# A transformer block's cross-attention: another order of outputs, scores and maxima, and a fold of full height

**Profiler page.** How to read it: one execution, slowest core, us unless ns; L and a number is a source line. 1 busy time by engine, 2 the same in 40 slices (tenths; PEclk the granted TensorE clock), 3 DMA queues, 4 the chain that set the end, 5 groups by cost and what they waited for, 6 DMA issues and landing times. The chain is left out here.

```text
span 2773.8 us, 39325 instructions
## 1 busy us (share of the span) xinstructions
PE 2406.0 (87%) x13204; PEld 1459.9 (53%) x13204; DVE 1658.6 (60%) x1892; ACT 1220.3 (44%) x1263; POOL 1657.8 (60%) x708
## 2 busy tenths in 40 slices
PE   2279999999999999999999999868649998488899
PEld 2144444444444444444444444358536665387788
DVE  4355766666657666667666666256348777666322
ACT  2224544444444444445444444333226665333554
POOL 0037888878878878878888788723115665423111
PEclk9979999999999999999999999979669999798899
DMA  3401112121111111111121211164134555463000
GB/s 116 155 35 47 58 50 76 42 63 62 42 65 61 49 58 61 50 59 59 50 76 42 62 64 43 32 198 136 42 141 149 174 172 161 141 161 76 15 17 29
DMA packets 142551, 221.15 MB, mean 80 GB/s; under 512 B 45068, under 2 KB 100252, under 8 KB 142504
## 3 DMA queue, kind: packets, MB, share of 16 engines
q1 hardware_dynamic: 142504, 220.55, 25.0%
HBM read 119.88 MB, written 49.25 MB: 61 GB/s over the span
## 5 line engine op out<-in xcount | busy, mean ns | idle before, releaser
L798 POOL TENSOR_TENSOR sums<-sums,probs 128x1024 f32<-128x1024 f32 x384 | 995.6, 2593 | 264.1 <-ACT probs L632 245.7
L708 DVE TENSOR_REDUCE maxima<-tops 128x2 f32<-128x1024 f32 x512 | 625.5, 1222 | 295.6 <-PE tops L570 295.6
L632 ACT ACTIVATE probs<-scores 128x2048 f32<-128x2048 f32 x256 | 480.8, 1878 | 411.5 <-PE scores L590 350.1
L602 PE MATMUL o_ps<-probs,v_tokens 128*64 128x512 f32 x2048 | 492.5, 602 | 0.0
L570 PE MATMUL tops<-k_hi,q_hi 64*128 64x512 f32 x1024 | 258.7, 502 | 57.4 <-DVE maxima L708 55.7
L602 PEld LDWEIGHTS o_ps<-probs,v_tokens 128*64 128x64 f32 x2048 | 129.9, 136 | 225.2 <-issue 206.6
L570 PEld LDWEIGHTS tops<-k_hi,q_hi 64*128 64x128 f32 x1024 | 96.5, 185 | 228.2 <-issue 125.3
L793 POOL TENSOR_TENSOR sums<-probs 128x1024 f32<-128x1024 f32 x64 | 183.4, 2866 | 44.5 <-ACT probs L632 44.5
L532 PE MATMUL work<-xt_hi,w_hi 128*128 (+1 forms) x384 | 175.9, 458 | 36.3 <-DMA w_lo<-w_split 26.8
L585 PE MATMUL scores<-q_hi,k_lo 64*128 64x512 f32 x1024 | 202.9, 392 | 0.0
L585 PE MATMUL scores<-q_hi,k_hi 64*128 64x512 f32 x1024 | 202.4, 391 | 0.5 <-ACT probs L632 0.2
(11 more groups left out here) (198 smaller groups left out, 4896.1 us busy)
## 6 DMA issues: line engine op xcount, KB each, us to landing
q_rotated<-q_rows SPq DMA_DIRECT2D x64, 256.0 KB, 2.4
k_rotated<-k_rows SPq DMA_DIRECT2D x64, 256.0 KB, 3.9
divisor<-inv_d SPq DMA_DIRECT2D x64, 256.0 KB, 3.9
o_self<-o_raw SPq DMA_DIRECT2D x32, 512.0 KB, 4.9
po_o_raw<-o_self SPq DMA_DIRECT2D x16, 1024.0 KB, 5.2
ca_q_swapped<-ca_q_rows SPq DMA_DIRECT2D x64, 256.0 KB, 2.4
o_cross<-ca_o_sb SPq DMA_DIRECT2D x32, 512.0 KB, 2.7
pc_o_raw<-o_cross SPq DMA_DIRECT2D x16, 1024.0 KB, 7.4
```

What stands on the lines that cost most here:

```text
L602: mm = nc.tensor.matmul(o_ps[head[h]], v[u][:, 2 * kp + j, head[h]], probs[s % 2][:, j, h], start=(s % 4 == 0 and j == 0), stop=(s % 4 == ...
L632: nc.scalar.activation(probs[s % 2][:], scores[:], ACT.Exp, scale=SCALE).then_inc(s_exp.sem, 1)
L708: nc.vector.tensor_reduce(maxima[:, qt // 4, j, :, qt % 4:qt % 4 + 1], tops[:], AX.X, ALU.max) \
L798: nc.gpsimd.tensor_tensor(sums[hf][:], sums[hf][:], probs[s % 2][:, j], ALU.add) \
```

**Starting point.**

| what | value |
|---|---|
| median of 3 runs | 2777.62 us (2775.0 to 2781.26) |
| profiled execution: time, span | 2775.54 us, 2773.8 us |
| granted TensorE clock, mean | 0.943 of full speed |
| TensorE busy over the span | 2406.0 us (87%) |
| VectorE / ScalarE / GpSimd busy | 1658.6 / 1220.3 / 1657.8 us |
| copies of the sums in cross-attention (32) | start 2083.3 to 2399.8 us |

**Task.**

```python
B, N, M = 4, 1024, 64; H, DH = 16, 64
q = rope(heads(cross_in @ ca_wq))              # 16 heads of 64
k, v = split(heads(layernorm(ctx) @ ca_wkv)); k = rope(k)
sim = einsum('bhnd,bhmd->bhnm', q, k) * DH ** -0.5
a = softmax(sim, axis=-1)
x = (einsum('bhnm,bhmd->bhnd', a, v) -> rows) @ ca_wo + ca_bo + x
```

**Change tried.** Sums and outputs of pair t-1 move ahead of the scores of pair t on TensorE; the maxima of pair t+1 are written to the banks of the sums (sum_ps) in place of those of the queries (work), and the waits follow; ScalarE and VectorE take their work in another order; the fold's operands get 128 rows with zeros in the unused ones, the negated maxima 64 x 512 in place of 16 x 1024.

```diff
-        row_max = sb("row_max", [P, 2, KT], F32)
-        neg_max = sb("neg_max", [2 * KT, KT, P], F32R)
-        heads = sb("heads", [2 * KT, P], F32R)
+        row_max = sb("row_max", [P, 4, 32], F32)
+        neg_mask = sb("neg_mask", [DH, KT // 2, P], F32)
+        neg_max = sb("neg_max", [P, HALF], F32R)
+        heads = sb("heads", [P, 2, P], F32R)
...
 # TensorE: maxima(t)
-                    done(pe, s_evac, t + 1, 2)
+                    done(pe, s_sum_read, t - 2, 1)
-                        mm = nc.tensor.matmul(work[:, qt * P:(qt + 1) * P], q_hi[u][:, qt * P:(qt + 1) * P], kv[b][:, 0],
+                        mm = nc.tensor.matmul(sum_ps[:, qt * P:(qt + 1) * P], q_hi[u][:, qt * P:(qt + 1) * P], kv[b][:, 0],
 # turn(t)
-                    nc.tensor.transpose(scores[0:2 * KT, 0:P], row_max[:].rearrange("p h q -> p (h q)"),
+                    nc.tensor.transpose(scores[:, 0:P], row_max[:].rearrange("p i a -> p (i a)"),
 # score(t)
-                                 (k_lo, q_hi[u][:, halves[i]]), (heads[:], shifts)]
+                                 (k_lo, q_hi[u][:, halves[i]]), (heads[:, i], neg_max[:])]
 # outputs(t)
-                    done(pe, s_sum_read, t - 1, 1)
+                    done(pe, s_mred, t + 1, 2)
 # step(t)
-                        done(pe, s_mred, t, 1)
                         queries(t + 2, 0)
                     if real(t):
                         turn(t)
                     if real(t + 2):
                         queries(t + 2, 1)
+                    if real(t - 1):
+                        outputs(t - 1, 1 - u, (b - 1) % B)
                     if real(t):
                         score(t, u, b)
                     if real(t + 1):
                         maxima(t + 1, 1 - u, (b + 1) % B)
-                    if real(t - 1):
-                        outputs(t - 1, 1 - u, (b - 1) % B)
...
 # ScalarE, step(t), in order (each with its waits as before):
-   evacuate queries t+2; q_hi t+1; probs t, p_hi t; divisor t-1 (sums), o_raw t-1
+   evacuate queries t+2; divisor t-1 (sums); q_hi t+1; o_raw t-1; probs t, p_hi t
 # VectorE, step(t), in order:
-   neg_max t; rotation sum t+1; p_lo t-1; q_lo t+1; reciprocal t-2; row_max t+1; cosine product t+2
+   p_lo t-1; neg_max t; rotation sum t+1; reciprocal t-2; q_lo t+1; cosine product t+2; row_max t+1
...
-                        turned = scores[0:2 * KT, 0:P].unsqueeze(1).to_broadcast([2 * KT, KT, P])
-                        nc.vector.tensor_tensor(neg_max[:], turned, keep.neg_block[:], ALU.mult).then_inc(s_shift.sem, 1)
+                        turned = scores[0:DH, 0:P].unsqueeze(1).to_broadcast([DH, KT // 2, P])
+                        nc.vector.tensor_tensor(neg_max[0:DH].rearrange("r (a q) -> r a q", q=P), turned, neg_mask[:],
+                                                ALU.mult).then_inc(s_shift.sem, 1)
...
-                            dst = row_max[:].rearrange("p h q -> p q h")[:, 4 * i:4 * i + 4]
-                            nc.vector.tensor_reduce(dst, work[:, halves[i]].rearrange("p (q h m) -> p q h m", h=2, m=M),
+                            dst = row_max[:, i, 0:KT].rearrange("p (h q) -> p q h", q=KT // 2)
+                            nc.vector.tensor_reduce(dst, sum_ps[:, halves[i]].rearrange("p (q h m) -> p q h m", h=2, m=M),
```

More of the change, by code:

```diff
@@ L161, in phase_setup @@
         s_in, s_mm, s_g, s_f, s_h = (sem(f"setup_{n}") for n in ("in", "mm", "g", "f", "h"))
-        loads = [(keep.ident[:], io["ident"]), (keep.neg_block[:], io["neg_block"].rearrange("p (a q) -> p a q", q=P)),
+        loads = [(keep.ident[:], io["ident"]),
                  (cond[:], io["cond"].rearrange("p (k b) -> p k b", b=B)),
@@ L1234, in phase_cross_attention @@
         kv = [sb(f"kv{b}", [P, 4, P], F32R) for b in range(B)]
-        row_max = sb("row_max", [P, 2, KT], F32)
-        neg_max = sb("neg_max", [2 * KT, KT, P], F32R)
-        heads_raw = sb("heads_raw", [2 * KT, P], F32)
-        heads = sb("heads", [2 * KT, P], F32R)
+        row_max = sb("row_max", [P, 4, 32], F32)
+        neg_mask = sb("neg_mask", [DH, KT // 2, P], F32)
+        neg_max = sb("neg_max", [P, HALF], F32R)
+        heads_raw = sb("heads_raw", [P, 2, P], F32)
+        heads = sb("heads", [P, 2, P], F32R)
         ones_raw = sb("ones_raw", [P, P], F32)
@@ L1311, in wait @@
                         after_sp(sp, counter, t, n, keep.s_carrier)
-                for dst, src in ((cos[:], io["cos"]), (sin[:], io["sin"]), (heads_raw[:], io["heads"]),
+                for dst, src in ((cos[:], io["cos"]), (sin[:], io["sin"]), (heads_raw[:], io["heads"].rearrange("p (i m) -> p i m", m=P)),
+                                 (neg_mask[:], io["cross_mask"].rearrange("p (a q) -> p a q", q=P)),
                                  (ones_raw[:], io["ones_block"])):
@@ L1374, in _ @@
                     nc.gpsimd.memset(as_f32(tile[:]), 0.0).then_inc(s_zero, 1)
-                pool.wait_ge(s_in, 64)
+                pool.wait_ge(s_in, 80)
                 def step(t, b):
@@ L1392, in _ @@
             def _(pe):
-                pe.wait_ge(s_const, 2)
+                pe.wait_ge(s_const, 4)
                 def queries(t, i):
@@ L1426, in score @@
                     for i in range(2):
-                        shifts = neg_max[:].rearrange("r a q -> r (a q)")[:, halves[i]]
                         parts = [(k_hi, q_hi[u][:, halves[i]]), (k_hi, q_lo[u][:, halves[i]]),
-                                 (k_lo, q_hi[u][:, halves[i]]), (heads[:], shifts)]
+                                 (k_lo, q_hi[u][:, halves[i]]), (heads[:, i], neg_max[:])]
                         for n, (w, x) in enumerate(parts):
@@ L1474, in _ @@
             def _(act):
-                act.wait_ge(s_in, 64)
+                act.wait_ge(s_in, 80)
                 nc.scalar.activation(ones[:], ones_raw[:], ACT.Copy).then_inc(s_const, 1)
@@ L1493, in step @@
                         split_w((t + 3) // B)
+                    if real(t - 1):
+                        after(act, s_sum, t - 1, 1)
+                        done(act, s_norm, t - 3, 1)
+                        nc.scalar.activation(divisor[1 - u][:], sum_ps[:], ACT.Copy).then_inc(s_sum_read.sem, 1)
                     if real(t + 1):
@@ L1498, in step @@
                         nc.scalar.activation(q_hi[1 - u][:], z[1 - u][:], ACT.Copy).then_inc(s_hi.sem, 1)
+                    if real(t - 1):
+                        after(act, s_pv, t - 1, 1)
+                        nc.scalar.activation(o_raw[1 - u][:], o_ps[:], ACT.Copy).then_inc(s_oraw.sem, 1)
                     if real(t):
@@ L1504, in step @@
                         nc.scalar.activation(p_hi[u][:], scores[:], ACT.Exp, scale=SCALE).then_inc(s_exp.sem, 1)
[L1505 to L1511, removed]
                 split_w(0)
@@ L1517, in _ @@
             def _(dve):
-                dve.wait_ge(s_in, 64)
+                nc.vector.memset(row_max[:], 0.0).then_inc(s_const, 1)
+                nc.vector.memset(as_f32(neg_max[:]), 0.0).then_inc(s_const, 1)
+                dve.wait_ge(s_in, 80)
                 def lo_w(hp):
@@ L1525, in step @@
                     u = b % 2
+                    if real(t - 1):
+                        after(dve, s_exp, t - 1, 2)
+                        done(dve, s_pv, t - 3, 1)
+                        nc.vector.tensor_tensor(p_lo[1 - u][:], probs[:], as_f32(p_hi[1 - u][:]), ALU.subtract) \
+                          .then_inc(s_plo.sem, 1)
                     if real(t):
@@ L1536, in step @@
                         nc.vector.tensor_tensor(z[1 - u][:], z[1 - u][:], z_swap[1 - u][:], ALU.add).then_inc(s_rope.sem, 1)
[L1537 to L1540, removed]
                     if b == B - 3 and real(t + 3):
                         lo_w((t + 3) // B)
[L1543 to L1546, removed]
                     if real(t - 2):
@@ L1554, in step @@
                     if real(t + 1):
-                        done(dve, s_turn, t, 1)
-                        for i in range(2):
-                            after(dve, s_max, t + 1, i + 1)
-                            dst = row_max[:].rearrange("p h q -> p q h")[:, 4 * i:4 * i + 4]
-                            nc.vector.tensor_reduce(dst, work[:, halves[i]].rearrange("p (q h m) -> p q h m", h=2, m=M),
-                                                    AX.X, ALU.max).then_inc(s_mred.sem, 1)
+                        after(dve, s_hi, t + 1, 1)
+                        nc.vector.tensor_tensor(q_lo[1 - u][:], z[1 - u][:], as_f32(q_hi[1 - u][:]), ALU.subtract) \
+                          .then_inc(s_lo.sem, 1)
                     if real(t + 2):
@@ L1566, in step @@
                         nc.vector.tensor_tensor(z[u][:], z[u][:], cos[:], ALU.mult).then_inc(s_rope.sem, 1)
+                    if real(t + 1):
+                        done(dve, s_turn, t, 1)
+                        for i in range(2):
+                            after(dve, s_max, t + 1, i + 1)
```

(21 more changed lines are left out.)

**After the run.** Run time went up by 1.5%.

The kernel became slower: 2819.05 us against 2778.4 us (medians of four runs each), a ratio of 1.015 with a 95% interval of 1.0137 to 1.0162.

What follows compares the result with a forecast made beforehand. The prediction took the 9.81 us transfer ring through GpSimd's product to bound each pair. Saving 0 to 0.2 us a pair, with about 1 us back for constants, it forecast about 3.6 us less: 2774 us, range 2748 to 2804.

Steps and rivals of the forecast that it cites:

- The pair's rhythm is set by the ring of transfers through GpSimd's product: SyncE's queue in cross-attention: broadcast to broadcast takes 9.81 us with no matmul in it, so TensorE does not set the rhythm.
- The change leaves this ring alone: SyncE's queue in cross-attention: every transfer descriptor and their order stay, so most TensorE time saved turns into waiting elsewhere.
- The way to a slower kernel: Copy of sums ahead of q_hi: GpSimd's product stretches from 2.6 to 3.4 us; 0.8 us on 31 pairs, 2802 us.
- What the change was to take from TensorE: TensorE idle time in cross-attention: up to 1.6 us for each of 32 pairs, some 50 us, if TensorE set the rhythm.
- The gap before the fold's weights: TensorE: the full-height fold should no longer hold its weight load back, 0.37 us each, two a pair.
- the wait for q_hi: TensorE idle ahead of the maxima, which the change takes away: 0.85 us a pair.
- The saving of 3.6 us: Whole kernel: 0 to 0.2 us a pair, mostly from early pairs, and about 1 us back; 2774 us.
- The 1 us for the larger constants: Start of the cross-attention stage: larger constants give back about 1 us of the saving.

**Why the prediction was wrong.**

The main cause of the loss is the new order on VectorE and ScalarE, not that on TensorE. With VectorE's row maxima put back ahead of the cosine product and ScalarE's q_hi (the high part of the queries) ahead of its copy of the sums, and all else left as changed, the kernel took 2761.66 us instead of 2819.05, and was faster than before (0.995). With the first of these moves alone it came down by 24 us, with the second alone by 27.

- **The pair's rhythm is set by the ring of transfers through GpSimd's product** (broadcast, product, store, keys, next broadcast), not by TensorE. This held before the change: with the full-height fold alone, TensorE's idle time before the fold's weights fell from 21.6 to 2.5 us, and the kernel only by 6 us, to 2769.3. It no longer held after: in the pair at 2256 us the product's store left 1.93 us after the product was over, where it had left 0.24 us after it.
- **The change leaves this ring alone, since it touches no transfer and no order of them**: this is the step that failed. The queue is served in order, so the ring holds whatever makes any transfer in it ready. The swap of rows waits for the evacuation of the queries, that for TensorE's second half of the queries behind the turn, and that for the row maxima. The change put the row maxima behind a cosine product that waits for the swap of the step itself: a second ring, 11.37 us long, closed through the queue. The late q_hi lengthened it: the operation for the low part of the queries (q_lo), which waits for q_hi, came 0.08 us ahead of the sine product, which then took 3.41 us for 2.4. From 2100 to 2400 us the queue's waits for that evacuation rose from 1.5 to 50.2 us, and those for GpSimd's product fell from 17.9 to 1.3. The swap went out 2.55 us behind the load of the compact sums, which opens a step, in place of 0.63, everything behind it later, and the pair took 11.71 us in place of 10.12 (medians).
- **The way to a slower kernel** that the prediction named was that ScalarE's copy of the sums holds q_hi back, that the rotation sum then slides under GpSimd's product, and that the product takes 3.4 us for 2.6 (2802 us). It had one of the two causes, and in the kernel as changed the wrong victim. The product was not stretched there: its median was 2704 ns before and 2732 ns after. The rotation sum was, from 1224 to 2794 ns, and the cosine product from 1226 to 3402 ns. These longer operations on VectorE lay in the new ring. The copies of the sums, first to last, grew apart by 41.0 us, 1.3 us for each of 31 pairs (1.6 in the medians), where 0.8 was priced. With the row maxima alone put back, the named way did show: the product took 3.43 us in the median, and the kernel 2795.27 us.
- **What the change was to take from TensorE** was priced at some 50 us. The gap before the fold's weights was sized rightly (21.6 us over the stretch), the wait for q_hi was not: at 0.85 us a pair it would be 27 us, and it was 12.3. Both nearly went (2.4 and 4.2 us after). It bought nothing, since the turn then waited 70.6 us for the row maxima from 2100 us on.
- **The saving of 3.6 us** does not come out of its own terms: 0 to 0.2 us on 32 pairs, less 1 us, is anything from 1 us more to 5.4 us less. The 1 us for the larger constants did not show: the first copy of the sums started at 2083.3 us before and 2083.5 after, and at 2079.4 to 2086.3 in the other kernels with these constants, a spread in which 1 us cannot be seen.

With the two moves undone the kernel is also 7.6 us below the one with the fold alone (0.995 against 0.9977 of before). Whether that comes from the outputs ahead of the scores, from the maxima in the banks of the sums or from VectorE's remaining order is not shown. Nor is it shown why the reciprocal ahead of the rotation sum, which gave nothing by itself, gave 8.6 us with the row maxima early.

**What to carry to other kernels.**

Where one in-order queue carries a loop of transfers, follow each transfer back to what makes it ready, over all engines, and add up the loop: an operation moved on VectorE can close a longer one though no transfer changes. Keep an operation that waits for a transfer behind those that the next transfer waits for (here the cosine product behind the row maxima). And when an order is changed on three engines at once, put each engine's part back by itself: the part on TensorE was not the one that cost.

**What the runs showed of the hardware.**

A VectorE operation with two operands in SBUF and a GpSimd product do not share their time; one stands until the other is through. In the kernel after, the rotation sum was issued at 2256.92 while GpSimd's product ran from 2255.96 to 2258.64; it ended at 2259.72, 1.08 us after the product. In the kernel before, the cosine product was issued at 2265.37, 0.04 us ahead of the sine product, which then took 3.43 us, 1.0 us more than the 2.4 it takes with nothing in its way. As a rule the one that was issued first went first, but not always by the recorded starts: of the 27 rotation sums of the kernel after that were issued during GpSimd's product, 22 ended 1.08 or 1.09 us after it, and 5, issued 0.36 to 0.59 us into it, took 1.2 us, and the product 3.8 to 4.1.

VectorE operations that read PSUM, and at most one operand from SBUF, were not held up. With the two moves undone, 56 halves of the row maxima ran wholly beside a GpSimd operation and took 680 to 695 ns, and 4 beside none 680 to 692. In the kernel after, 26 of the products that make the negated maxima ran wholly beside one and took 673 to 677 ns, and 3 beside none 674 to 677.

The Trainium skill, SBUF — State Buffer, section "Who interferes with whom", states this as an exclusive lock on a shared pair of ports, in which issue order decides who blocks, for VectorE instructions with two SBUF inputs beside a GpSimd instruction that reads SBUF, and not for those with at most one SBUF input. The trace agrees, with the numbers above, but for the five rotation sums that went first although GpSimd's record began earlier. By that rule VectorE or GpSimd pays for the same pair of operations, depending on which comes first, and the two orders here show it: 3.43 us for the sine product before, and 3.42 us for the cosine product after, issued at 2262.61 while the sine product ran.
